# Second attention: one transposing DMA for both halves of a row block's weights

**Trace summary.** One profiled execution on the slowest core, in us unless ns is written; L12 is line 12 of the kernel. 1 busy time (PEld: TensorE's weight loads), 2 busy tenths in 40 slices (PEclk: granted clock), 3 DMA queues, 4 the chain that ended last, 5 costly groups with the idle time before them and its releaser, 6 DMA issues.

```text
span 2331.9 us, 40700 instructions
## 1 busy us (share of the span) xinstructions
PE 2204.9 (95%) x14826; PEld 1422.1 (61%) x14830; DVE 1756.8 (75%) x2677; ACT 1302.6 (56%) x1963; POOL 540.7 (23%) x873
## 2 busy tenths in 40 slices
PE   6998989997699999999999999999999989999999
PEld 4544444443366666676776666676666667677665
DVE  5454545467798887887888788788878878888986
ACT  3232323225276666765666676567657656766761
POOL 2888986725200000010000000000100010001000
PEclk8999999998799999999999999999999999999999
DMA  9787797735399999999999999999999999999890
GB/s 263 243 191 259 200 290 197 209 107 124 98 188 175 173 185 147 190 194 206 170 172 185 147 192 184 210 165 182 169 159 184 193 206 153 194 169 179 165 180 37
DMA packets 1164088, 421.65 MB, mean 181 GB/s; under 512 B 1115763, under 2 KB 1115763, under 8 KB 1163891
## 3 DMA queue, kind: packets, MB, share of 16 engines
q1 hardware_dynamic: 1150498, 381.21, 84.1%
q0 software_dynamic: 10240, 33.56, 4.4%
q10 hardware_dynamic: 3152, 4.20, 0.5%
HBM read 98.52 MB, written 45.63 MB: 62 GB/s over the span
## 4 chain that ended last, share of the span: by engine, by line
PE 64%; issue 2%; DVE 2%; SPq 2%; DMA 2%; ACT 1%; DVEq 0%; POOL 0%; ACTq 0%
PE ps L60 21%; PE ps L61 21%; PE ps L62 21%; DMA weightsT<-weights 2%; SPq L1471 2%; DVE row_max L1676 1%; ACT weights L1570 1%; PE ps L1932 1%; PE ps L1931 1%; ACT weights L1576 0%; SPq L1474 0%; DVE row_max L1678 0%; PE ps L1955 0%; DVE weightsT L1845 0%; PE ps L2023 0%
## 5 line engine op out<-in xcount | busy, mean ns | idle before, releaser
L1570 ACT ACTIVATE weights<-ps,row_max 128x1024 f32<-128x1024 f32 (+1 forms) x512 | 525.0, 1030 | 402.8 <-DVE row_max L1678 402.7
L1676 DVE TENSOR_REDUCE row_max<-ps 128x1 f32<-128x1024 f32 (+1 forms) x512 | 552.1, 1120 | 196.2 <-PE ps L62 188.4
L1657 DVE SCALAR_TENSOR_TENSOR weights<-weights,row_sum 128x1857 f16<-128x1857 f32 x256 | 550.9, 2152 | 29.1 <-ACT weights L1576 28.7
L1576 ACT ACTIVATE weights<-weights,row_sum 128x1857 f16<-128x1857 f32 x256 | 473.0, 1848 | 137.3 <-DMA weightsT<-weights 93.7
L60 PE MATMUL ps<-weightsT,values 128*128 128x256 f16 x1792 | 488.4, 273 | 1.0 <-issue 1.0
L62 PE MATMUL ps<-weightsT,values 128*128 128x256 f16 x1792 | 488.5, 273 | 0.0
L61 PE MATMUL ps<-weightsT,values 128*128 128x256 f16 x1792 | 488.5, 273 | 0.0
L60 PE MATMUL ps<-big,qT 128*128 128x512 f16 (+2 forms) x1152 | 413.1, 361 | 36.5 <-ACT weights L1570 25.5
L1541 POOL COPY weights<-weights 128x63 f16<-128x63 f16 x256 | 60.3, 236 | 1524.4 <-ACT weights L1576 1524.4
L61 PE MATMUL ps<-big,qT 128*128 128x512 f16 (+2 forms) x1152 | 412.3, 360 | 0.0
L62 PE MATMUL ps<-big,qT 128*128 128x512 f16 (+2 forms) x1152 | 411.4, 360 | 0.0
(11 more groups left out here) (273 smaller groups left out, 3482.2 us busy)
## 6 DMA issues: line engine op xcount, KB each, us to landing
values<-v_scr SPq DMA_DIRECT2D x16, 832.0 KB, 5.6
k_scr<-k_stage SPq DMA_DIRECT2D x16, 801.0 KB, 7.6
big<-k_scr SPq DMA_DIRECT2D x16, 801.0 KB, 5.9
ctx_raw<-in_ctx_dram SPq DMA_DIRECT2D x12, 1024.0 KB, 13.5
v_scr<-xT SPq DMA_DIRECT2D x12, 1024.0 KB, 5.2
wp_raw<-in_L_xattn_Wq_dram POOLq DMA_DIRECT2D x32, 256.0 KB, 4.7
fp_raw<-in_L_ffn_w_up_dram SPq DMA_DIRECT2D x16, 512.0 KB, 5.9
wq_scr<-wp_spl POOLq DMA_DIRECT2D x32, 256.0 KB, 4.6
```

The source lines that it names most:

```text
L1570: nc.scalar.activation(sc[:, q, o:o + w], scores_half(f), ACT.Exp, bias=mx[:, q, 2:3], scale=1.0 / (SQ * SX), accum_out=rs[:, q, f:f + 1]) ...
L1576: nc.scalar.activation(hl[:, q, 0, 0:NK], sc[:, q, :], ACT.Copy, scale=rs[:, q, 3:4]).then_inc(h_done, 1)
L1657: nc.vector.scalar_tensor_tensor(dst, src, scale, hi, ALU.mult, ALU.subtract).then_inc(done, 1)
L1676: last = nc.vector.reduce_max(mx[:, q, f:f + 1], scores_half(f), AX.X)
```

**Starting point.**

| what | value |
|---|---|
| time, median of 3 runs (range) | 2334.49 us (2331.39 to 2340.75) |
| the profiled execution: its time, its span | 2333.75 us, 2331.9 us |
| TensorE matmuls busy | 2204.9 us (95%) |
| VectorE busy | 1756.8 us (75%) |
| ScalarE busy | 1302.6 us (56%) |
| GpSimd busy | 540.7 us (23%) |
| queue with the transposes, share of 16 DMA engines' span | 84.1% |
| chain that ended last | TensorE 64%, issue 2%, VectorE 2%, DMA queue 2%, DMA 2%, ScalarE 1% |

**Reference program.**

```python
def _L1_xattn_ref(latents, context, Wq, Wk, Wv, Wo):
    hidden_states = jnp.concatenate([context, latents], axis=1)
    q = (latents @ Wq).reshape(b, q_len, N_KV_HEADS, N_GROUPS, HEAD_DIM)
    k = (hidden_states @ Wk).reshape(b, kv_len, N_KV_HEADS, HEAD_DIM)
    v = (hidden_states @ Wv).reshape(b, kv_len, N_KV_HEADS, HEAD_DIM)
    scores = jnp.einsum('bqhgd,bkhd->bhgqk', q, k) * scale
    attn = jax.nn.softmax(scores.astype(jnp.float32), axis=-1)
    out = jnp.einsum('bhgqk,bkhd->bqhgd', attn, v)
    return out.reshape(b, q_len, N_HEADS * HEAD_DIM) @ Wo

x = x + _L0_xattn_ref(_layernorm(x), ctx_4096, ...)
x = x + _L0_ffn_ref(_layernorm(x), ...)
x = x + _L1_xattn_ref(_layernorm(x), ctx_4096, ...)   # the change is here
x = x + _L1_ffn_ref(_layernorm(x), ...)
```

**Change tried.** Each row block's two transposing transfers become one: it is issued when the low half is ready, covers the 3840 columns of both halves, and counts 16 on the semaphore `t_done` where the two counted 32. The waits on `t_done` change with it.

```diff
                 sp.wait_ge(pv_done, G + 1)
                 sp.wait_ge(hi_packed, G * QT + q + 1)
-                sp.dma_start_transpose(pT[:, h % 2, 0:KT1, q * 128:(q + 1) * 128], hl[:, q, 0, :]).then_inc(t_done[q], 16)
                 sp.wait_ge(lo_packed, G * QT + q + 1)
                 sp.wait_ge(lo_done, G * QT + q + 3)
-                sp.dma_start_transpose(pT[:, h % 2, KT1:2 * KT1, q * 128:(q + 1) * 128], hl[:, q, 1, :]
+                sp.dma_start_transpose(pT[:, h % 2, :, q * 128:(q + 1) * 128], hl[:, q, :, :].rearrange("p s n -> p (s n)")
                                        ).then_inc(t_done[q], 16)
...
-                act.wait_ge(t_done[q], (G + 1) * 32)
+                act.wait_ge(t_done[q], (G + 1) * 16)
...
-                pe.sem_inc(s, 32)
+                pe.sem_inc(s, 16)
...
-                            pe.wait_ge(t_done[q], (G + 2) * 32)
+                            pe.wait_ge(t_done[q], (G + 2) * 16)
```

**Predicted.** TensorE, busy 99.59 of 100 us in the second attention, was taken to bound the kernel; 0.3 us of lateness in each of 16 passes added 5 us, giving 2339 us, range 2312 to 2380.

**Outcome.** The edit hardly moved the run time (+0.33%).

The changed kernel takes 2343.36 us (median of 22 runs) against 2335.88 us for the kernel before (22 runs): ratio 1.0033, 95% interval 1.002 to 1.0045. It is 7.5 us slower, a third of a per cent. The profiled execution of it has a span of 2344.5 us.

What follows compares the result with a forecast made beforehand.

Steps and rivals of the forecast that it cites:

- the regular heads absorb it: Second attention: weights waiting for the merged transfer start 0.3 us late, covered by ScalarE's 2.71 us idle for a row maximum.
- the merged landing: Second attention, per row block: one landing of 4.9 us plus 2.19 us for a further transfer, 7.1 us.
- ScalarE's slack before the next row maximum: Regular heads of the second attention: ScalarE idled 2.71 us after the weights that wait for the transfer.
- 16 passes times 0.3 us: Second attention: 0.3 us of lateness added once per pass of key/value head and batch, 5 us in all.
- a queue backed up by loads: Around key, value and projection loads: 93.7 us in 51 waits; both halves go out back to back, merging hardly matters.
- Two full landings for the merged transfer: Slower rival, second attention: nothing overlaps, 9.8 us landing, 77 us over 256 half heads, 2412 us; chance of slower 0.33.
- Less time in the queue: Faster rival: one issue's lower fixed cost cuts a fifth of the 93.7 us of waits, 2316 us; chance of faster 0.18.

**Why the prediction was right about the size and wrong about the place.**

The forecast was 2339 us with half a per cent either way as likeliest; 2343.36 us was measured, ratio 1.0033 (1.002 to 1.0045): inside that half per cent, and a real if small loss.

**The main cause.** The change makes the kernel 7.5 us slower because the first half of the weights starts its transpose late where the hardware loop jumps back, and a jump then costs TensorE more. That it is the jumps: with the two transfers put back only in the four heads around each of them, and 200 of 256 transfers still merged, the kernel took 2336.3 us, ratio 1.0004, and the loss was gone. With the loop written out, so that nothing jumps, merged and split transfers took 2315.34 and 2313.9 us. In the profiled executions TensorE's gaps at the six jumps went from 27.6 to 37.1 us, and its time at half clock from 27.3 to 34.1 us.

**A late start, not a long transfer.** Two transfers of 1920 columns that are both issued only when the second half is ready took 2343.42 us, ratio 1.0028 (1.0016 to 1.0041): the same as the merged one. In the one trace of that kernel the gaps at the jumps hardly grew (28.5 us), but the time at half clock did (41.0 us).

**How the late start does it is not isolated by a run.** What the traces suggest is the engines' code, of which a page runs through the DMA engines at each of these jumps. In the merged kernel with the values' load moved away from the jump, a page of code ran at 5.84 us behind the start of TensorE's gap, when the transposes' packets from 1.24 to 6.04 us were ending, and TensorE stood idle a second time until 8.30 us; with two transfers the page ran at 2.59 us, between the halves. The Trainium skill, "Runtime: NRT & Kernel Launch", section "Instruction fetch mechanics", says that a taken branch whose target is outside the buffered code waits for a DMA to bring that page; the trace agrees, with 16,384-byte instruction packets at these jumps and TensorE on again 1.3 to 1.9 us behind one of them at 25 of 30 restarts, 2.0 to 2.7 us at the rest. The Trainium skill, "DMA: Bandwidth & Descriptors", section "Queues, rings and completion order", says that a DMA engine alternates between the queues it has work for, packet by packet. By that a page would slip between a transfer's packets; in the kernel after 13 of 99 pages did, one of them at 1817.03 us, while 43 ran where a transfer ended and 36 with no transposes running. Before, 49 of 98 ran among the transposes.

**Right: the regular heads absorb it.** The forecast put the merged landing at 7.1 us, one landing plus one further transfer; it measured 6.4 us. It expected ScalarE's slack before the next row maximum to take up the delay. It did: ScalarE's wait for the transfers rose from 93.7 to 205.3 us, its waits for row maxima and row sums fell by 79.6 and 22.1 us, and TensorE was busy for all of 1100 to 1280 us before and after. With the loop written out the merged kernel waited 225.2 us, and it took only 1.4 us more than with two transfers, within the measurement.

**Wrong: the step "16 passes times 0.3 us".** The forecast added 0.3 us of late landing once for each of the 16 passes of key/value head and batch. That gave 5 us, near the measured 7.5, but for a reason that does not exist: the agreement is luck. No loss comes with each pass; it comes with six jumps, one for every two passes. The forecast took the waits that it saw for a queue backed up by loads, and held that merging "hardly changes the order" there. It did not ask why, before the change, TensorE's long gaps (3.44 us at 1285 us) came every second pass when every pass loads keys and values. With the first half early again at the jumps alone, no loss was left to measure.

**Rivals.** Two full landings for the merged transfer, 9.8 us and 2412 us, did not come: 6.4 us. Less time in the queue did show (84.1 to 79.7% of the span, and a landing of 6.4 us where two transfers issued back to back took 6.7 us), but bought nothing where TensorE sets the pace.

**Open.** The three jumps at which an output projection is loaded add 2.8 us of gaps in the traces of before and after (16.4 to 19.1 us), but 3 us less with the merged transfer when the values' load is moved (19.0 to 16.1 us); one trace each does not say whether they take part. TensorE, ScalarE and VectorE all jump back, and no run separates which engine's jump the late start makes dearer.

**What to carry to other kernels.**

A transfer that is off the critical path can still cost time where a hardware loop jumps back: start it there as early as its data allow (two transfers helped only with the first one early), or write the loop out (here 22 us of 2336, three times what the change cost). In a trace, look for recurring gaps of the bounding engine, count them, and ask what has that period before costing anything else. A doubled wait on an engine with slack is no loss by itself: look whether its other waits shrank by as much.

**What was not expected of the hardware.**

- The jumps of one loop of two units cost the kernel before 22 us (2335.9 against 2313.9 us with the loop written out). At each of the three jumps without a load of the output projection TensorE stood still for 2.9 to 4.8 us, with 3.4 us at half clock behind it.
- One transposing transfer of 3840 columns landed in 6.4 us (median), two of 1920 issued back to back in 6.7 us from the first issue. Its issue held the queue for 4.6 us, the two of the kernel before took 2.0 and 2.25 us.
- GpSimd's copy of 128 x 2 elements went from a mean of 302 ns to 597 ns, with a longest of 2153 ns (2069 ns before), about the length of VectorE's pass over the low part (2160 ns). No run isolated this; GpSimd's busy time rose from 540.7 to 616.7 us without showing in the kernel's time.
